# Message sums of two heads folded by GpSimd ahead of the output product of a graph network

## The chip, the cores and the metric

The kernel runs on one core of a Trainium2 chip, as one launch. The time is device time in microseconds (us), the median of three runs. PE is TensorE (the matrix engine), DVE VectorE, ACT ScalarE, POOL GpSimd, and SP the engine that only issues DMAs here. Each engine runs its own instructions in program order and waits on semaphores for the others.

## The reference, cut to what matters

A graph of 3125 nodes with 256 features and 50000 edges goes through two networks. The second has three layers of attention between the ends of each edge, and it is the end of each layer that is changed:

```python
Q = (h @ Wq.T + bq).reshape(-1, H, DH)          # H = 4 heads of DH = 64
K, V = ...                                      # the same
attn = softmax(einsum('ehd,egd->ehg', Q[src], K[tgt]) / sqrt(DH), axis=-1)
msg = einsum('ehg,egd->ehd', attn, V[tgt]).reshape(-1, 256)
msg = msg + Ee[et]                              # one of three rows by edge type
proj = msg @ Wo.T + bo
m = segment_sum(proj, src, n_nodes)
hidden = relu(layer_norm(hidden + m, ln_g, ln_b))
```

After three layers a two-layer network on the nodes is added to x, and that is the output. Everything is float32.

## The kernel before, in words

The sum over edges is taken before the product with Wo, since the product is linear: the edge pass of a layer adds up messages by source node, and the node stage multiplies the sums by Wo once per node.

The edges are sorted by windows of 16 source nodes and cut into tiles of 128. In the edge pass (`edges1`) POOL gathers key and value rows by indirect DMA, PE turns the keys, makes the scores and then the message sums, and DVE takes the softmax and adds each tile's sums into `acc1` in SBUF (L1366). `acc1` holds, for each of 25 blocks of 128 nodes and each of 4 heads, 128 partitions x 128 nodes. A head has only 64 dimensions: the two halves of the partitions hold two partial sums of the same 64 dimensions, which have still to be added.

The node stage (`middle` on each engine; after the third pass its place is taken by the last network) works on 13 pairs of blocks, the last pair with one block. For one pair, PE's `output` (L1818) turns the two blocks of the old hidden state (L1826), adds four products with Wo, one per head (L1829), and a product of edge-type counts with a small table (L1833), in one PSUM bank per pair. Each of the four products takes all 128 partitions of `acc1` against `wo`, whose 64 rows of the head are loaded twice, into both halves, so that the product itself adds the partial sums. The small table is the product of the type rows with Wo and the bias, made once per layer in PE's `opening` (L1842, L1843).

DVE takes mean and variance of a pair in `variance` (L1421 to L1434), ACT the root (L993), DVE the scales in `scales` (L1443 to L1449), ACT the norm (L1001); PE turns the normed block (`turn_block`, L1854), ACT applies gain, offset and relu (`turned`, L1012), and PE projects keys and values (L1698) and queries (L1708) of the next layer, which DVE adds biases to (L1306, L1313). The key/value product has one bank for all blocks. After the third layer PE does the two products of the last network instead (L1885, L1894), ACT its relu (L1050), DVE two sums (L1492, L1493), and POOL stores the output block (L810) from two buffers in turn.

The order is written out by hand. `opening` does the outputs of pairs 0 to 2 and the first turn. Then for pair p: for each of its blocks b, the turn of b + 1 and the projection of b; then the output of pair p + 3. DVE takes the variance of pair p + 2 at the even block of p, and its scales at the odd one. ACT's opening does the roots and norms of the first blocks ahead of its first `turned`. POOL in `middle` waits for the output of pair p (`mid["y"]`), clears the pair's part of `acc1` for the next layer (L797), and stores the pair's new hidden blocks (`put_hidden`, L751), each as ACT finishes it; the buffers of these are four. SP loads the weights near the end of the edge pass (`output_loads`), and the old hidden blocks four pairs ahead.

Of the kernel before, what the change touches and what calls it, by code (L numbers as in the profile page):

```python
# [26 lines left out]
P = 128  # L27
# [40 lines left out]
def gnn(nc, a, out):  # L68
    ctx = ExitStack()
    with ctx:  # L70
# [239 lines left out]
        wo = at(ring, 0, HEADS, HID)  # L310
        eeT = at(ring, 1024, HEADS, 4, parts=DH)
# [59 lines left out]


# [41 lines left out]
        def _(sp):  # L414
# [192 lines left out]
            def output_loads(l):  # L607

                after(e1["o_psum"], l * TILES + (TILES - 2 * GT))
                for z in range(2):  # L610
                    sp.dma_start(ring[DH * z:DH * (z + 1), 0:1024], lay("w_o", l)).then_inc(layer_loads, 16)
                sp.dma_start(ring[0:DH, 1024:1040], lay("e_T", l)).then_inc(layer_loads, 16)
                sp.dma_start(borow, lay("b_o", l)).then_inc(layer_loads, 16)
                load_old(l, 0)
                sp.dma_start(lng, lay("ln_g", l)).then_inc(layer_loads, 16)
                sp.dma_start(lnb, lay("ln_b", l)).then_inc(layer_loads, 16)
                after(e1["o_psum"], l * TILES + (TILES - GT))
                for p in range(1, OLD):
                    load_old(l, p)
# [35 lines left out]
        def _(pool):  # L655
# [136 lines left out]

            def middle(l):
                for p in range(PAIRS1):
                    pool.wait_ge(mid["y"], l * PAIRS1 + (p + 1))
                    hold(pool)
                    pool.memset(work[:, 2 * p * 512:(2 * p + len(live(p))) * 512], 0.0).then_inc(mid["clear"], 1)  # L797
                    for b in live(p):
                        put_hidden(l + 1, b)
# [5 lines left out]
            edges1(LAYERS - 1)  # L805


            for b in range(LIVE):
                pool.wait_ge(fin["o"], b + 1)
# [6 lines left out]
        def _(act_):  # L816
# [199 lines left out]
            def opening(l):  # L1016
# [7 lines left out]
                act_.wait_ge(layer_loads, (l + 1) * 96)  # L1024
# [37 lines left out]
        def _(v):  # L1062
# [393 lines left out]
            def middle(l):  # L1456
# [12 lines left out]
                v.wait_ge(mid["clear"], (l + 1) * PAIRS1 + 1)  # L1469
# [27 lines left out]
        def _(pe):  # L1497
# [320 lines left out]
            def output(l, p):  # L1818

                q, n = p % OLD, len(live(p))  # L1820
                pe.wait_ge(m_old[q], l * (32 * len(range(q, PAIRS1, OLD))) + 32 * (p // OLD + 1))
                hold(pe)
                for j, b in enumerate(live(p)):
# [4 lines left out]
                    for h in range(HEADS):  # L1828
                        mm(y, acc1[:, b, h, :], wo[:, h, :], start=False, stop=False)  # L1829
# [6 lines left out]
            def opening(l):  # L1836
                pe.wait_ge(layer_loads, (l + 1) * 96)
# [3 lines left out]
                for h in range(HEADS):  # L1841
                    mm(banks[7][0:4, 0:HID], eeT[:, h, :], wo[0:DH, h, :], start=h == 0, stop=False)  # L1842
# [128 lines left out]
```

## Time and profile before

| | |
|---|---|
| three runs | 4700.9, 4689.8, 4697.9 us; median 4697.9 |
| profiled execution | 4696.85 us, its span 4695.2 us |
| busy: PE, DVE, ACT, POOL | 81%, 70%, 26%, 63% of the span |
| node stages | 2629.8 to about 2792, 3594.6 to about 3755, 4553.6 to the end |
| chain that ended last | PE 47%, issue 12%, DVE 7%, DMA 6%, ACT 6%, POOL 4% |
| products with Wo, L1829 | 600 instructions, median 380 ns, spaced by about 228 ns |
| POOL in the node stages | 26 clearings (L797), stores L751 and L810 |
| mean of an L704 on POOL | 1012 and 1034 ns (two forms) |

The span runs from the first instruction to the last. A row of the order of time gives start, duration, engine, line, operation, what it writes and reads, and how many were merged; in brackets the idle time of the engine ahead of it and what ended it. Matmuls overlap: the durations of successive ones add up to more than the time they take, so the distance from one start to the next is what counts.

### The profile page before, as it was taken

The page shows a single profiled execution, that of the slowest core. Times are in us where ns is not written, and L with a number is a line of the kernel's source. Part 1 is how long each engine was busy: PE and PEld are TensorE (multiplying, and loading weights), DVE is VectorE, ACT ScalarE, POOL GpSimd, SP SyncE. Part 2 cuts the span into 40 slices and gives each one's busy share as a digit, 9 for nine tenths or more (in the row PEclk, how much of TensorE's full clock was granted, in tenths as well). Part 3 has the DMA queues.
Part 4 walks back from the last instruction along what each step waited for, and adds up shares of the span by engine and source line. Part 5 has one row for each costly group of instructions (what it writes and reads, how often), then busy time and mean ns, then how long its engine had stood idle before and what let it go on. Part 6 is the DMA issues. An engine that isn't in the chain of part 4 may idle for free.

```text
span 4695.2 us, 140120 instructions
## 1 busy us (share of the span) xinstructions
PE 3797.5 (81%) x36172; PEld 2923.0 (62%) x36173; DVE 3296.9 (70%) x9314; ACT 1239.0 (26%) x2644; POOL 2974.5 (63%) x3107
## 2 busy tenths in 40 slices
PE   5455447778778977888888888888888979999988
PEld 3222225556554445777777657777776567777777
DVE  9766636666665544888888538888886478888874
ACT  0111114444442122222222222222222222222223
POOL 4677767777772136777777227777774177777741
PEclk7666668777788989999999999999999999999999
DMA  9333337788742135666661236666622366666312
GB/s 389 92 118 118 115 94 140 146 142 142 141 82 55 62 105 163 164 180 168 168 169 34 74 112 168 180 168 166 171 66 53 106 163 176 171 170 173 93 34 69
DMA packets 625388, 621.89 MB, mean 132 GB/s; under 512 B 430446, under 2 KB 490270, under 8 KB 620544
## 3 DMA queue, kind: packets, MB, share of 16 engines
q0 software_dynamic: 196448, 443.25, 35.2%
q1 hardware_dynamic: 417600, 167.04, 15.1%
q10 hardware_dynamic: 11232, 10.23, 0.6%
q8 instruction: 60, 0.98, 0.1%
q14 instruction: 48, 0.39, 0.0%
HBM read 671.77 MB, written 123.01 MB: 169 GB/s over the span
## 4 chain that ended last, share of the span: by engine, by line
PE 47%; issue 12%; DVE 7%; DMA 6%; ACT 6%; POOL 4%; DVEq 1%; ACTq 1%; POOLq 0%; SPq 0%
PE bank L1779 16%; PE bank L1793 7%; ACT side L984 5%; PE bank L1775 5%; PE bank L1761 4%; DMA ring<-dst_rows,work 4%; POOL ring L725 4%; PE bank L1698 3%; DVE work L1342 3%; PE bank L1829 3%; PE bank L1708 2%; DMA work<-edge_records 1%; PE bank L1674 1%; PE bank L1833 1%; PE bank L1614 1%
## 5 line engine op out<-in xcount | busy, mean ns | idle before, releaser
L788 POOL DMA_INDIRECT ring<-kv_rows,work x1776 | 1772.0, 998 | 592.4 <-issue 458.4
L1779 PE MATMUL bank<-big,side 128*128 x7104 | 1059.5, 282 | 0.0
L1779 PEld LDWEIGHTS bank<-big,side 128*128 128x128 f32 x7104 | 936.9, 192 | 49.2
L725 POOL DMA_INDIRECT ring<-dst_rows,work x592 | 590.7, 998 | 191.7 <-issue 162.3
L1775 PE MATMUL bank<-neg,work 128*128 128x256 bf16 x1776 | 484.9, 273 | 223.3 <-ACT side L984 215.9
L1342 DVE TENSOR_REDUCE work<-bank 128x32 f32<-128x512 f32 x888 | 575.4, 683 | 54.3 <-PE bank L1779 52.9
L973 ACT ACTIVATE work<-work 128x64 f32<-128x64 f32 x444 | 114.0, 257 | 1676.5 <-DVE work L1353 1663.3
L1395 DVE TENSOR_TENSOR work<-bank,work 128x1024 f32<-128x1024 f32 x444 | 543.7, 1225 | 15.4
L1366 DVE TENSOR_TENSOR work<-work,bank 128x64 f32 x1776 | 393.0, 221 | 221.7 <-DVE work L1366 102.3
L1761 PE MATMUL bank<-ident,ring 128*128 128x128 f32 x3552 | 510.8, 282 | 46.8 <-DMA ring<-kv_rows,work 34.7
L1793 PE MATMUL bank<-work,ring 128*64 128x64 f32 x14208 | 514.1, 225 | 22.1 <-DVE work L1366 12.2
L1793 PEld LDWEIGHTS bank<-work,ring 128*64 128x64 f32 x14208 | 461.2, 138 | 84.2 <-issue 55.0
L984 ACT ACTIVATE side<-bank 128x512 f32<-128x512 f32 x888 | 482.6, 595 | 113.5 <-PE bank L1761 63.1
L1614 PE MATMUL bank<-big,work 96*128 x1184 | 397.7, 494 | 63.0 <-issue 27.1
L1761 PEld LDWEIGHTS bank<-ident,ring 128*128 128x128 f32 x3552 | 380.3, 141 | 102.5 <-DMA ring<-kv_rows,work 36.6
L1775 PEld LDWEIGHTS bank<-neg,work 128*128 128x128 bf16 x1776 | 176.2, 99 | 315.2 <-issue 315.2
L1614 PEld LDWEIGHTS bank<-big,work 96*128 96x128 f32 x1184 | 274.1, 243 | 120.2 <-issue 75.3
L1228 DVE TENSOR_TENSOR big<-big,bank 32x260 f32 x592 | 251.0, 424 | 117.2 <-DVE big L1228 111.1
L1239 DVE TENSOR_TENSOR work<-bank,ring 128x512 f32<-128x512 f32 x296 | 204.7, 692 | 169.8 <-DMA ring<-dst_rows,work 97.9
L704 POOL DMA_INDIRECT edge_records<-side,work x196 | 198.3, 1012 | 139.7 <-DVEq L1146 77.4
L1535 PE MATMUL bank<-work 128*128 128x208 bf16 x392 | 127.6, 345 | 165.8 <-DVE work L1081 165.8
L704 POOL DMA_INDIRECT edge_records<-ring,work x196 | 202.7, 1034 | 60.2 <-issue 57.2
(244 smaller groups left out, 4660.5 us busy)
## 6 DMA issues: line engine op xcount, KB each, us to landing
edge_records<-ring POOLq DMA_DIRECT2D x37, 1024.0 KB, 41.0
work<-edge_records SPq DMA_DIRECT2D x148, 256.0 KB
ring<-kv_rows,work POOLq DMA_INDIRECT x1776
kv_rows<-side SPq DMA_DIRECT2D x75, 256.0 KB, 2.0
work<-edge_packs SPq DMA_DIRECT2D x444, 40.0 KB
hiddenT<-ring POOLq DMA_DIRECT2D x75, 128.0 KB, 2.0
ring<-dst_rows,work POOLq DMA_INDIRECT x592
big<-big SPq DMA_DIRECT2D x36, 256.0 KB, 3.2
```

The source lines that it names most:

```text
L704: pool.indirect_dma_start(rect, bass.IndirectOffsetOnAxis(ap=slot[z][:, j:j + 1], axis=0), recc[z][:, j, :], None, bounds_check=all_rows, ...
L725: pool.indirect_dma_start(qg[t], None, qrows, bass.IndirectOffsetOnAxis(ap=rec[g][:, k, R_DST:R_DST + 1].bitcast(I32), axis=0), bounds_che ...
L788: pool.indirect_dma_start(kv[t], None, kvrows, bass.IndirectOffsetOnAxis(ap=index[g][:, k:k + 1].bitcast(I32), axis=0), bounds_check=live_ ...
L984: sc_.activation(kTh[z], banks[z][:, :], ACT.Copy).then_inc(e1["T"], 1)
L1342: v.tensor_reduce(sc[:, 2 * z:2 * z + 2, :], banks[2 + z][:, :].rearrange("p (k c n) -> p k c n", k=2, n=WIN), AX.X, ALU.max).then_inc(e1[ ...
L1366: v.tensor_tensor(sums, sums, sum_bank(g)[:, DH * k:DH * (k + 1)].rearrange("p (h n) -> p h n", n=WIN), ALU.add).then_inc(e1["added"], 1)
L1395: v.tensor_tensor(A[:, :, :, :], att[:, :, :].unsqueeze(3).broadcast_to([P, GT, 16, WIN]), pk[g][:, :, 0:WIN].unsqueeze(2).broadcast_to([P ...
L1614: t = mm(banks[2 + 2 * (g % 2) + z][:, HID * (k % 2):HID * (k % 2 + 1)], lh[g % 2][0:R_OH, P * k:P * (k + 1)], big[0:R_OH, bass.ds(ws[k], ...
L1761: t = nc.tensor.transpose(banks[z][:, HID * k + P * j:HID * k + P * (j + 1)], kv[g * GT + 2 * z + k][:, P * j:P * (j + 1)], ident[:, :])
L1775: mm(banks[2 + z][:, cs:cs + 16 * WIN], mk[g][:, P * k:P * (k + 1)], neg[:, :], start=True, stop=False)
L1779: m = mm(banks[2 + z][:, cs + 8 * WIN * j:cs + 8 * WIN * (j + 1)], kT[k][:, P * j:P * (j + 1)], q, start=False, stop=j == 1)
L1793: m = mm(sum_bank(g)[half:half + DH, DH * k:DH * (k + 1)], kv[g * GT + k][:, HID + DH * j:HID + DH * (j + 1)], A[:, k, HEADS * j:HEADS * ( ...
```

## The change

POOL adds the two halves of `acc1` before PE reads it, and puts two heads under each other on the partitions. For a pair of blocks it copies the upper half of the even heads (0 and 2) to the lower half of a scratch tile `turned`, and the lower half of the odd heads (1 and 3) to its upper half; then it adds `turned` to the lower half of the even heads, and to the upper half of the odd heads, writing both into the even heads' place in `acc1`. Each of the four instructions waits for the one before. Then 128 partitions hold 64 dimensions of an even head and 64 of the odd one after it, and `output` multiplies two of these with 128 rows of Wo in their natural order, in place of four.

`wo` is loaded once, 128 rows by 512, with one DMA in place of two; the type rows `eeT` are laid out the same way, so the table takes two products in place of four. POOL does the folds of pairs 0 to 3 in an `opening` when the edge pass's last sums are in, and the fold of pair p + 4 after the clearing of pair p (in the last layer: ahead of the store of the even block 2p). PE waits for a pair's fold before its output.

```diff
-        wo = at(ring, 0, HEADS, HID)
-        eeT = at(ring, 1024, HEADS, 4, parts=DH)
+        wo = at(ring, 0, HEADS // 2, HID)
+        eeT = at(ring, 1024, HEADS // 2, 4)
+        turned = ring[:, 512:1024].rearrange("p (b h n) -> p b h n", b=2, h=2)
+        FOLDS, LEAD = 4, 4
+        CLEARS = PAIRS1 * (FOLDS + 1)
+        def folded(l, p):
+            cleared = 0 if isinstance(l, int) else max(p + 1 - LEAD, 0)
+            return l * CLEARS + (1 + FOLDS * (p + 1) + cleared)
...
-                for z in range(2):
-                    sp.dma_start(ring[DH * z:DH * (z + 1), 0:1024], lay("w_o", l)).then_inc(layer_loads, 16)
-                sp.dma_start(ring[0:DH, 1024:1040], lay("e_T", l)).then_inc(layer_loads, 16)
+                sp.dma_start(ring[:, 0:512], lay("w_o", l)).then_inc(layer_loads, 16)
+                sp.dma_start(ring[:, 1024:1032], lay("e_T", l)).then_inc(layer_loads, 16)
...
+            def fold(l, p):
+                bs = slice(2 * p, 2 * p + len(live(p)))
+                low, high = slice(0, DH), slice(DH, P)
+                t = turned[:, 0:len(live(p)), :, :]
+                pool.tensor_copy(t[low], acc1[high, bs, 0::2, :]).then_inc(mid["clear"], 1)
+                pool.wait_ge(mid["clear"], folded(l, p) - 3)
+                hold(pool)
+                pool.tensor_copy(t[high], acc1[low, bs, 1::2, :]).then_inc(mid["clear"], 1)
+                pool.wait_ge(mid["clear"], folded(l, p) - 2)
+                hold(pool)
+                pool.tensor_tensor(acc1[low, bs, 0::2, :], acc1[low, bs, 0::2, :], t[low], ALU.add
+                                   ).then_inc(mid["clear"], 1)
+                pool.wait_ge(mid["clear"], folded(l, p) - 1)
+                hold(pool)
+                pool.tensor_tensor(acc1[high, bs, 0::2, :], acc1[high, bs, 1::2, :], t[high], ALU.add
+                                   ).then_inc(mid["clear"], 1)
+                pool.wait_ge(mid["clear"], folded(l, p))
+                hold(pool)
+            def opening(l):
+                pool.wait_ge(e1["added"], l * TILES + (TILES + 1))
+                hold(pool)
+                for p in range(LEAD):
+                    fold(l, p)
             def middle(l):
+                opening(l)
                 for p in range(PAIRS1):
                     pool.wait_ge(mid["y"], l * PAIRS1 + (p + 1))
                     hold(pool)
                     pool.memset(work[:, 2 * p * 512:(2 * p + len(live(p))) * 512], 0.0).then_inc(mid["clear"], 1)
+                    pool.wait_ge(mid["clear"], l * CLEARS + (1 + FOLDS * min(p + LEAD, PAIRS1) + (p + 1)))
+                    hold(pool)
+                    if p + LEAD < PAIRS1:
+                        fold(l, p + LEAD)
                     for b in live(p):
                         put_hidden(l + 1, b)
...
             edges1(LAYERS - 1)
+            opening(LAYERS - 1)
             for b in range(LIVE):
+                if b % 2 == 0 and b // 2 + LEAD < PAIRS1:
+                    fold(LAYERS - 1, b // 2 + LEAD)
                 pool.wait_ge(fin["o"], b + 1)
                 pool.dma_start(rows(out, b), fo[b % 2]).then_inc(f_out[b % 2], 16)
...
             def output(l, p):
+                pe.wait_ge(mid["clear"], folded(l, p))
...
-                    for h in range(HEADS):
-                        mm(y, acc1[:, b, h, :], wo[:, h, :], start=False, stop=False)
+                    for h in range(HEADS // 2):
+                        mm(y, acc1[:, b, 2 * h, :], wo[:, h, :], start=False, stop=False)
...
-                for h in range(HEADS):
-                    mm(banks[7][0:4, 0:HID], eeT[:, h, :], wo[0:DH, h, :], start=h == 0, stop=False)
+                for h in range(HEADS // 2):
+                    mm(banks[7][0:4, 0:HID], eeT[:, h, :], wo[:, h, :], start=h == 0, stop=False)
```

The waits for `layer_loads` count five loads in place of six, DVE's wait at the end of `middle` counts with CLEARS, and the host lays out `w_o` and `e_T` in the new order.

## Rows read from the trace of the kernel before

**Rows 1.** Busy time by stretch: length, each engine's busy time (instructions), granted clock, DMA
```profile
2652.10:2792.60 140.50, 129.91 (x779) 81.33 (x778) 60.95 (x224) 33.81 (x84) 24.68 (x37) 1.00 0.34 105
4576.50:4671.00 94.50, 93.06 (x509) 73.22 (x509) 40.89 (x198) 39.52 (x113) 10.34 (x19) 1.00 0.22 69
4671.00:4695.20 24.20, 12.76 (x72) 9.92 (x70) 7.15 (x27) 7.50 (x22) 3.23 (x6) 0.80 0.19 65
```

**Rows 2.** The chain that ended last, in one pair: start, duration, what
```profile
2705.33 0.81 issue
```

**Rows 3.** Order of time on PE, a pair of layer 1
```profile
2690.54 0.44 PE L1854 MATMUL bank<-ident,ring 128*128 128x128 f32 x2
...
2702.96 0.44 PE L1854 MATMUL bank<-ident,ring 128*128 128x128 f32 x2
...
2709.93 0.44 PE L1826 MATMUL bank<-ident,ring 128*128 128x128 f32 x2
2710.20 1.89 PE L1829 MATMUL bank<-ring,work 128*128 128x256 f32 x8
2712.02 0.69 PE L1833 MATMUL bank<-ring 4*128 4x256 f32 x2
```

**Rows 4.** Order of time on PE, the opening of layer 1
```profile
2629.77 3.57 PE L1842 MATMUL bank<-ring 64*4 64x256 f32 x8 [2.30 <-DVE work L1366]
...
2634.21 0.69 PE L1826 MATMUL bank<-ident,ring 128*128 128x128 f32 x2
...
2652.05 0.66 PE L1854 MATMUL bank<-ident,ring 128*128 128x128 f32 x4
```

**Rows 5.** Groups of POOL instructions by shape: busy us, mean ns | idle before
```profile
L766 POOL MEMSET big<- 64x512 f32 x24 | 13.0, 543 | 0.0
...
L675 POOL TENSOR_SCALAR_AFFINE_SELECT neg<-neg 128x256 bf16<-128x256 bf16 x1 | 0.5, 505 | 0.1
...
L663 POOL TENSOR_SCALAR_AFFINE_SELECT work<-work 128x128 bf16<-128x128 bf16 x1 | 0.3, 292 | 0.1
```

**Rows 6.** Order of time on DVE and POOL, at the start and in the preparation
```profile
6.72 0.36 DVE L1070 CAST work<-work 128x392 f32<-128x392 int32 x1
6.89 1.45 POOL L680 MEMSET ring<- 128x1456 f32 x1
7.12 1.43 DVE L1071 CAST work<-work 128x392 bf16<-128x392 f32 x1
...
176.35 6.43 DVE L1081 TENSOR_TENSOR work<-work 128x1456 bf16<-128x1456 bf16 x4 [0.57 <-DVE work L1143]
176.85 2.03 POOL L704 DMA_INDIRECT edge_records<-side,work  x1 [8.97 <-DVEq L1146]
```

**Rows 7.** Order of time on PE, a pair of the last layer
```profile
4606.33 0.44 PE L1854 MATMUL bank<-ident,ring 128*128 128x128 f32 x2
...
4607.49 1.03 PE L1894 MATMUL bank<-work,ring 128*128 128x256 f32 x4
...
4615.92 0.44 PE L1854 MATMUL bank<-ident,ring 128*128 128x128 f32 x2
```

**Rows 8.** The same pair on POOL, DVE and ACT
```profile
4609.74 0.54 POOL L810 DMA_DIRECT2D out<-side  x1 [6.34 <-DVE side L1493]
...
4610.27 0.16 DVE L1425 TENSOR_TENSOR ring<-ring 128x2 f32<-128x2 f32 x1 [0.15 <-DVE ring L1421]
...
4611.73 0.43 DVE L1493 TENSOR_TENSOR side<-side,ring 128x256 f32<-128x256 f32 x1
...
4613.06 0.16 DVE L1449 TENSOR_TENSOR ring<-ring 128x2 f32<-128x2 f32 x1
...
4613.38 0.56 ACT L1001 ACTIVATE ring<-bank,ring 128x256 f32<-128x256 f32 x1 [0.46 <-DVE ring L1449]
```

**Rows 9.** Order of time on POOL and ACT, a pair of layer 1
```profile
2705.51 0.97 POOL L797 MEMSET work<- 128x1024 f32 x1
...
2710.24 0.56 ACT L1001 ACTIVATE ring<-bank,ring 128x256 f32<-128x256 f32 x1 [1.12 <-DVE ring L1449]
```

More of the change, by code:

```diff
@@ L1023, in opening @@
                 root(l, 1)
-                act_.wait_ge(layer_loads, (l + 1) * 96)
+                act_.wait_ge(layer_loads, (l + 1) * 80)
             def following(l, b):
@@ L1468, in middle @@
                     put_q(l + 1, p)
-                v.wait_ge(mid["clear"], (l + 1) * PAIRS1 + 1)
+                v.wait_ge(mid["clear"], (l + 1) * CLEARS + 1)
                 hold(v)
@@ L1836, in opening @@
             def opening(l):
-                pe.wait_ge(layer_loads, (l + 1) * 96)
+                pe.wait_ge(layer_loads, (l + 1) * 80)
                 pe.wait_ge(e1["added"], l * TILES + (TILES + 1))
                 hold(pe)
-                for h in range(HEADS):
-                    mm(banks[7][0:4, 0:HID], eeT[:, h, :], wo[0:DH, h, :], start=h == 0, stop=False)
+                for h in range(HEADS // 2):
+                    mm(banks[7][0:4, 0:HID], eeT[:, h, :], wo[:, h, :], start=h == 0, stop=False)
                 mm(banks[7][0:4, 0:HID], ident[0:1, 0:4], borow, start=False, stop=True).then_inc(mid["eb_psum"], 1)
@@ L1956 @@
         "b_kv": np.concatenate([arr(L1_gnn_bk), arr(L1_gnn_bv)], 1),
-        "w_o": layers_T(L1_gnn_Wo).reshape(LAYERS, HEADS, DH, HID).transpose(0, 2, 1, 3).reshape(LAYERS * DH, -1),
-        "e_T": eT.reshape(LAYERS * DH, -1), "b_o": arr(L1_gnn_bo),
+        "w_o": layers_T(L1_gnn_Wo).reshape(LAYERS, 2, P, HID).transpose(0, 2, 1, 3).reshape(LAYERS * P, -1),
+        "e_T": eT.reshape(LAYERS, DH, 2, 2, 4).transpose(0, 3, 1, 2, 4).reshape(LAYERS * P, -1), "b_o": arr(L1_gnn_bo),
         "ln_g": by_dim(L1_gnn_ln_g), "ln_b": by_dim(L1_gnn_ln_b),
```

## The prediction

> **What bounds the kernel now.** I read the share of each engine first, then the chain that ended last, then the order of time on each engine for one pair of node blocks, and last the early rows in which VectorE and GpSimd get in each other's way. PE's share of the whole span averages stages with different limits, so only the stages that the change touches are read on: the node stage after each of the three edge passes. There PE is busy 129.9 of 140.5 us at full clock in the first, and 93.1 of 94.5 in the last [rows 1]. The chain agrees: it goes through a pair of blocks from PE piece to PE piece, the only gap being 0.81 us in which the second key/value product waits for DVE to empty bank 7 [rows 2]. So a product that goes from PE there shortens the time, as long as nothing else comes to be late.
>
> One pair takes 12.42 us in layers 1 and 2 (turn at 2690.54 to turn at 2702.96), and 5.45 of it are the two output blocks of L1826, L1829 and L1833, from 2709.93 to the next turn at 2702.96 + 12.42 = 2715.38 [rows 3]. In the last layer a pair with the same two output blocks takes 9.59 us (4606.33 to 4615.92) [rows 7].
>
> **The products.** The four products of a block are eight instructions (the product of float32 words is done in two), and from the first of them to L1833 it is 2712.02 - 2710.20 = 1.82 us [rows 3]. The change takes two of four, with the same 128 rows and 256 columns each, so 0.91 us a block. 25 blocks a layer are 6 in the opening (pairs 0 to 2) and 19 after it: 19 x 0.91 = 17.3 us a layer, if PE stays the bound. The bias product (L1842) goes from 8 to 4 instructions of 3.57 us in all [rows 4], so it saves some 1.8 us of PE, which waits for the first fold anyway. One weight DMA less on SP's queue is worth nothing: these loads are issued some 10 us ahead of their use.
>
> **The fold.** POOL gets four instructions a pair, each on 64 partitions x 512 words (the last pair: 256), each waiting for the one before. No copy and no sum on POOL stands in the trace. Below, the nearest row is its clearing of 64x512, 0.543 us, which reads nothing. Above: the selection, which reads and writes, takes 0.292 us for 128 elements a partition and 0.505 for 256 [rows 5], 1.66 ns for each more; at 512 a copy is then 0.505 + 256 x 1.66 ns = 0.93 us. Its reading is 0.93 - 0.54 = 0.39 us of that, and a sum with a second stream 0.93 + 0.39 = 1.32 us. The idle time ahead of a selection that waits for the one before it is 0.1 us [rows 5]; with the semaphore instruction between them I count 0.15. So a fold F is between 4 x 0.54 + 0.6 = 2.8 us and 2 x 0.93 + 2 x 1.32 + 0.6 = 5.1 us. I take copies at 0.70 and sums at 1.20, nearer to the upper rows since these read: F = 4.4 us.
>
> The Trainium skill (GPSIMD Engine Reference, 3.1 Elementwise) gives 4497 ns for a two-input sum of 2048 elements on that engine; a quarter, an estimate from that page, is 1.12 us. No row of this trace shows one. By it F would be 4.2 us and the sum some 2 us lower.
>
> **POOL's queue.** In the middle stage POOL clears a pair (0.97 us), folds the pair four ahead, and issues two stores of 0.54 us: 6.5 us of a period of 10.6, so it isn't full. A fold is asked for some two pairs before PE needs it. The store of the next even block stands behind the fold; its block has four buffers, so that costs nothing. In the last layer the even output store stands behind a fold too; VectorE needs that buffer again a whole pair later.
>
> **Who shares POOL's way to memory.** Early in this trace the two engines hold each other up. A DVE cast of 392 elements takes 0.36 us (L1070), and 1.43 us (L1071) when POOL's clearing of 1.45 us has started 0.2 us ahead of it: it ends at 8.55, 0.2 us after that clearing [rows 6]. In the other direction: L1081 on DVE, which reads two operands from SBUF, runs four times from 176.35 at 1.6 us each, and POOL's L704, which reads its index from SBUF and takes about 1.0 us on the average, takes 2.03 us there: it ends at 178.88, 0.9 us after the first L1081 [rows 6]. So the two exclude each other for a whole instruction where both want that way. Nothing of the kind slows the node stages now: POOL only clears and issues there. A fold, though, reads SBUF all through, and DVE's statistics (L1425 to L1434, L1443 to L1449) and L1493 nearly all take two operands from SBUF. No row shows a POOL sum beside them; at the least it costs nothing, at the most every step waits out one POOL instruction.
>
> The Trainium skill (SBUF — State Buffer, Who interferes with whom) states that a DVE instruction with two SBUF inputs contends with a GpSimd instruction that reads SBUF, and that whoever came second blocks fully. By that page every fold instruction would hold DVE, and the sum would be the one below; the first rival is the sum without a hold.
>
> I take the hold as real, with one DVE step slipping into each of POOL's gaps, and follow it.
>
> *Last layer.* POOL's store of the odd block is at 4609.74, so the fold starts at about 4610.4; DVE's statistics of the next pair start at 4610.27, the same moment, in every pair, as both follow from L1493 [rows 8]. Unheld, DVE goes from L1425 at 4610.27 to the end of L1449 at 4613.22 [rows 8]. Held, with 0 at the fold's start: copies to 0.9 and 1.8, sums to 3.2 and 4.6, the variance steps at 0, 0.9, 1.8 and 3.2; L1493 follows at 4.6 and L1449 ends 1.49 us later, at 6.1 instead of 2.8. That is F - 1.1 = 3.3 us late. Is there cover? The next turn (4615.92) needs the norm that ends at 4613.94, 2.0 us of slack [rows 7, 8], of which the shorter output takes 1.82. The loop from L1894's end (4607.49 + 1.03 = 4608.52) over DVE and ACT to the norm's end is 5.42 us, a semaphore 0.1, and 2.19 from the turn (4606.33) to L1894's end: 7.7 us, against PE's 9.59 - 1.82 = 7.77. So a hold comes out in full: 7.7 + 3.3 = 11.0 us a pair, 1.4 more than now. Folds run beside pairs 0 to 8; pair 0 I put to the opening. 8 x 1.4 = +11.3 us, and pair 9 with its one block gives 0.9 back: +10.4 us.
>
> *Layers 1 and 2.* The clearing at 2705.51 puts the fold beside the statistics here too, but there is slack. The norm that waits for L1449 starts at 2710.24 [rows 9], and its result is needed by the second turn of the next pair, some 2 us after the first at 2715.38. Held, the variance ends some 3.2 us later and the scales 3.0; with PE's period at 10.6 the norm is still ready 2 us ahead. What repeats here is norm (0.71), the ACT pass L1012 (0.81), the store (0.6), the clearing (1.07), the fold, the last variance step (0.15) and the way to the end of the scales (1.85): 5.2 + F = 9.6 us, under 10.6. So 17.3 us each, 34.6 for the two. It is no longer covered from F = 5.4.
>
> *Openings.* DVE's last sum lets PE go at 2629.77, and the first turn is at 2652.05 [rows 4]. Fold 0 ends at 2629.7 + 4.4 = 2634.1, just where the first output starts now (2634.21) [rows 4]. The three outputs lose 6 x 0.91, so PE would be done at about 2646.6, 5 us earlier; but DVE's first statistics now fall beside folds 2, 3 and 4, and ACT's first pass stands behind the second root: between 2 us earlier and 1 us later than now. I take 1 us earlier: 3 us over three layers.
>
> **The sum.** -34.6 + 10.4 - 3.0 = -27.2 us, against the profiled execution's own 4696.85 us (span 4695.2 and 1.65 around it), 1 us under the median of 4697.9: 4669.6, say 4670 us. With F at 2.8: last layer about -2, openings -9, 4651; at 5.1: last layer +16, openings +3, 4681.
>
> **Rivals.**
> (1) *Nobody is held.* DVE's small steps win the way to memory whenever they ask, or don't need it. Then all 57 blocks count, 51.9 us, and the openings 5 each: 4696.85 - 67 = 4630 us. For it: no row shows a DVE sum of two operands held up by POOL. Against it: the held cast, and the held L704 [rows 6].
> (2) *The clock falls.* PE would wait 3 us of every 11 in the last layer, and several us at the end of each opening. In the last 24.2 us now PE is busy 12.8 us and the granted clock is 0.80, a mean of the two levels 2.4 and 1.2 GHz [rows 1]. If the last layer falls to the lower one, the 2.19 us of PE in the loop double: 8 x 2.2 = 18 us lost again, 4688. Against it: PE would still work 70% of the time there, against 53% in that tail.
> (3) *POOL is the bound, slower than before.* If the copies across partition halves or the sums are far slower than the selection's slope says, then in the middle the loop of 5.2 + F passes 12.42 at F = 7.2, and the last layer is at 6.6 + F. At F = 7: middle -2 x 9.5 x 0.2 = -4, last layer 8 x 4.0 - 0.9 = +31, third fold ready at 21 + 3.6 = 24.6 against 22.3 us now and held steps on top, +9 over the openings: 4733 us. It decides for slower from about F = 6, where middle -23, last layer +23 and openings +5 cancel. For it: no row of such an instruction at all. Against: the selection's price [rows 5].
> That the products don't halve is out: the instructions' shapes don't change.
>
> **Chances.** Forecast 0.58, (1) 0.18, (2) 0.12, (3) 0.12. A measurement of this kernel tells some 0.2% (9.4 us) from nothing. Faster by more: the forecast and (1) and a little of (2), 0.77; within: most of (2), 0.11; slower: 0.12. The range goes from 4634, near (1), to 4692, over (2) and the start of (3).
>
> **What would show it.** L1829 at 300 executions in place of 600, at the same spacing. Middle pairs at 10.6 us. In the last layer, L1425 to L1449 stretched, with ends that fall on POOL's, and pairs of about 11 us: if they are 7.8, rival (1) is right; if the granted clock there is below 1, (2). A fold of more than 5.4 us, start to start, makes the middle pairs longer than 10.6 and the prediction wrong on its largest term.

## The result, and the profile after

| | before | after |
|---|---|---|
| median of the runs compared | 4696.7 us (4 runs, 4689.8 to 4700.9) | 4665.2 us (4 runs, 4664.5 to 4665.6) |
| profiled execution, its span | 4696.85, 4695.2 us | 4664.48, 4662.7 us |

The ratio is 0.9934, interval 0.9920 to 0.9949: the change takes off 0.5 to 0.8%, and 4665 stands 5 us under the forecast of 4670. But the sum of the forecast came out because its terms were wrong in opposite directions. This table sets the terms beside what the two profiled executions show. An opening is counted from the first table product (L1842, after: L1885) to the first turn (L1854, after: L1897); the rest of a node stage from there to the last turn. A pair is counted from its first turn to that of the next; the first pair of a stage starts where the opening ends.

| term | forecast | measured |
|---|---|---|
| three openings | -3.0 | 22.28, 22.83, 22.88 to 25.35, 25.33, 25.29: **+8.0** |
| layers 1 and 2 after the opening | -34.6 | 131.6 to 117.2, twice: **-28.8** |
| last layer after the opening | +10.4 | 102.5 to 95.5: **-7.0** |
| everything else (edge passes, start, tail) | 0 | **-4.7** |
| sum | -27.2 | -32.5 |

The last line but one is no effect of the change that could be shown: over the twelve profiles of this study the first node stage began anywhere between 2621 and 2632 us, whichever way the node stage was written. So the stages are compared, and 5 us of a total explain nothing.

The groups of instructions by shape, first of all (busy us, mean ns | idle before). The products stand at 300 in place of 600, and the fold's instructions have prices now:

```profile
L1872 PE MATMUL bank<-ring,work 128*128 128x256 f32 x300 | 93.1, 441 | 0.0
...
L812 POOL TENSOR_TENSOR work<-work,ring 64x512 f32<-64x512 f32 x36 | 45.3, 1257 | 6.6 <-POOL ring L809 6.6
...
L806 POOL COPY ring<-work 64x512 f32<-64x512 f32 x36 | 21.9, 609 | 57.2 <-DVE work L1408 52.6 <-POOL work L832 2.7 <-POOL work L816 1.7
```

**Layers 1 and 2.** The order of time on PE in a pair of layer 1 answers to [rows 3]: the first turn, the products of the second output block, the next pair's first turn.

```profile
2685.93 0.44 PE L1897 MATMUL bank<-ident,ring 128*128 128x128 f32 x2
...
2695.03 1.03 PE L1872 MATMUL bank<-ring,work 128*128 128x256 f32 x4
2695.99 0.69 PE L1876 MATMUL bank<-ring 4*128 4x256 f32 x2
2696.62 0.44 PE L1897 MATMUL bank<-ident,ring 128*128 128x128 f32 x2
```

From turn to turn it is 10.69 us where it was 12.42. The four product instructions of a block take 0.96 us, start to next line, where eight took 1.82, and no fold holds PE up. On POOL the same pair (compare [rows 9]) shows the clearing, the fold, and room behind it:

```profile
2699.21 0.95 POOL L832 MEMSET work<- 128x1024 f32 x1
2700.33 0.61 POOL L806 COPY ring<-work 64x512 f32<-64x512 f32 x1 [0.17 <-POOL work L832]
...
2703.34 1.27 POOL L816 TENSOR_TENSOR work<-work,ring 64x512 f32<-64x512 f32 x1 [0.18 <-POOL work L812]
2705.34 0.56 POOL L759 DMA_DIRECT2D hiddenT<-ring  x1 [0.73 <-POOL work L816]
```

**The opening.** PE's order of time, which answers to [rows 4]:

```profile
2625.25 1.87 PE L1885 MATMUL bank<-ring 128*4 128x256 f32 x4 [2.07 <-DVE work L1408]
...
2629.79 0.66 PE L1869 MATMUL bank<-ident,ring 128*128 128x128 f32 x2 [1.73 <-POOL work L816]
2630.24 1.91 PE L1872 MATMUL bank<-ring,work 128*128 128x256 f32 x4
...
2650.60 1.11 PE L1897 MATMUL bank<-ident,ring 128*128 128x128 f32 x4
```

PE waits 1.73 us for the first fold, and then four product instructions need 1.84 us (2630.24 to 2632.08), almost twice their 0.96. The table of stretches (length, busy us of PE, PEld, DVE, ACT, POOL, then granted clock, DMA) says why:

```profile
2625.20:2630.00 4.80, 3.01 (x7) 0.70 (x8) 0.00 (x0) 0.37 (x1) 4.01 (x5) 0.50 0.88 284
2630.00:2640.00 10.00, 10.00 (x24) 5.72 (x23) 2.83 (x10) 0.00 (x0) 8.39 (x10) 0.50 0.14 36
2640.00:2650.60 10.60, 10.60 (x26) 5.99 (x25) 7.58 (x23) 2.71 (x5) 7.25 (x7) 0.50 0.00 0
2650.60:2656.00 5.40, 4.75 (x10) 2.21 (x10) 0.00 (x0) 2.42 (x6) 2.46 (x4) 0.50 0.14 49
2656.00:2775.00 119.00, 109.39 (x682) 64.13 (x681) 74.38 (x223) 31.45 (x78) 50.74 (x66) 1.00 0.38 121
```

The granted clock is 0.50, the lower level of 1.2 GHz, for 30 us, though PE works without a gap from 2630 to 2650. Before the change it was 0.50 only at first:

```profile
2629.80:2634.20 4.40, 4.40 (x10) 0.90 (x10) 0.00 (x0) 0.00 (x0) 0.00 (x0) 0.50 0.87 284
2634.20:2638.40 4.20, 4.20 (x13) 3.03 (x12) 0.00 (x0) 0.37 (x1) 0.00 (x0) 0.63 0.13 26
2638.40:2652.10 13.70, 13.70 (x62) 9.59 (x61) 5.37 (x32) 2.71 (x5) 0.96 (x1) 1.00 0.06 19
```

**The last layer.** One pair on DVE, which answers to [rows 8], and the fold beside it on POOL:

```profile
4576.56 0.16 DVE L1467 TENSOR_TENSOR ring<-ring 128x2 f32<-128x2 f32 x1 [0.15 <-DVE ring L1463]
...
4577.48 0.60 DVE L1473 TENSOR_SCALAR ring<-ring 128x2 f32<-128x2 f32 x1
...
4578.31 1.20 DVE L1476 TENSOR_TENSOR ring<-ring 128x2 f32<-128x2 f32 x1
...
4579.87 1.34 DVE L1535 TENSOR_TENSOR side<-side,ring 128x256 f32<-128x256 f32 x1
...
4582.11 0.16 DVE L1491 TENSOR_TENSOR ring<-ring 128x2 f32<-128x2 f32 x1
```

```profile
4576.63 0.65 POOL L806 COPY ring<-work 64x512 f32<-64x512 f32 x1
4577.44 0.61 POOL L809 COPY ring<-work 64x512 f32<-64x512 f32 x1 [0.16 <-POOL ring L806]
4578.23 1.25 POOL L812 TENSOR_TENSOR work<-work,ring 64x512 f32<-64x512 f32 x1 [0.19 <-POOL ring L809]
4579.66 1.27 POOL L816 TENSOR_TENSOR work<-work,ring 64x512 f32<-64x512 f32 x1 [0.18 <-POOL work L812]
```

The hold is there: L1476 works on two words a partition, takes 0.16 us elsewhere and 1.20 here, and ends at 4579.51, with the sum beside it (4579.48); L1535, 0.43 us elsewhere, takes 1.34. From L1467 to the end of L1491 it is 5.7 us, against 2.95 before [rows 8]: 2.8 us late. Yet the pairs are not longer than before the change. PE goes on:

```profile
4581.42 0.44 PE L1897 MATMUL bank<-ident,ring 128*128 128x128 f32 x2
...
4583.45 0.38 PE L1897 MATMUL bank<-ident,ring 128*128 128x128 f32 x2
4584.34 1.13 PE L1928 MATMUL bank<-ring,work 128*128 128x128 f32 x8 [0.51 <-ACT ring L1092]
```

The norm that follows L1491 feeds the second of these turns, at 4583.45, and it doesn't wait. The hold comes through one step later, by ACT's queue:

```profile
4582.42 0.56 ACT L1043 ACTIVATE ring<-bank,ring 128x256 f32<-128x256 f32 x1 [1.33 <-DVE ring L1491]
4582.89 0.80 ACT L1054 ACTIVATE ring<-bank,ring 128x128 f32<-128x128 f32 x2
4583.57 0.63 ACT L1092 ACTIVATE ring<-bank,ring 128x128 f32<-128x128 f32 x2
```

The norm (L1043) waits for the late scales, the two passes behind it wait with it, and the next product of PE (L1928) waits 0.51 us for the second of them; one pair earlier it waited 0.81 us. Eight pairs average 8.60 us, where they took 9.59 [rows 7] and 11.0 was forecast.

### The profile page after: what moved, and what is told of

It reads as the page before. It is cut to its first block, busy times and chain, and to the rows that moved or that the text cites. A ratio compares the mean times of both kernels' runs of the same rounds, so it can differ in the third digit from the quotient of the medians.

```text
span 4662.7 us, 139992 instructions
## 1 busy us (share of the span) xinstructions
PE 3736.8 (80%) x35860; PEld 2865.1 (61%) x35861; DVE 3353.8 (72%) x9314; ACT 1241.5 (27%) x2644; POOL 3116.6 (67%) x3263
## 4 chain that ended last, share of the span: by engine, by line
PE 44%; issue 13%; DVE 8%; DMA 8%; ACT 6%; POOL 5%; DVEq 1%; ACTq 1%; POOLq 0%; SPq 0%
PE bank L1821 15%; PE bank L1835 7%; ACT side L1026 6%; PE bank L1817 5%; DMA ring<-dst_rows,work 5%; POOL ring L733 4%; PE bank L1803 4%; DVE work L1384 3%; PE bank L1740 3%; PE bank L1750 2%; PE bank L1872 2%; DMA work<-edge_records 1%; PE bank L1716 1%; PE bank L1876 1%; DVE bank L1392 1%
## 5 line engine op out<-in xcount | busy, mean ns | idle before, releaser
L1656 PE MATMUL bank<-big,work 96*128 x1184 | 381.8, 478 | 59.9 <-issue 28.6
L1270 DVE TENSOR_TENSOR big<-big,bank 32x260 f32 x592 | 251.1, 424 | 117.2 <-DVE big L1270 111.1
L1656 PEld LDWEIGHTS bank<-big,work 96*128 96x128 f32 x1184 | 264.0, 234 | 113.8 <-issue 71.5
```

What stands on the lines that cost most here:

```text
L1656: t = mm(banks[2 + 2 * (g % 2) + z][:, HID * (k % 2):HID * (k % 2 + 1)], lh[g % 2][0:R_OH, P * k:P * (k + 1)], big[0:R_OH, bass.ds(ws[k], ...
```

## The experiments

Two questions are open. *The openings:* why does the clock stay low? One theory is the wait of 1.73 us for the first fold; its rival is the product mix itself, with half of the 128-row products gone. *The last layer:* is DVE held by POOL's reading of SBUF, and is that all that parts 8.60 us a pair from the 7.77 of PE's work?

**Idle products where the wait is.** Two products (128x128 by 256) into a bank that nobody reads, between the table product and the first output.

```diff
                 mm(banks[7][0:4, 0:HID], ident[0:1, 0:4], borow, start=False, stop=True).then_inc(...)
+                idle_products(2)
                 for p in range(3):
                     output(l, p)
```

> Two idle products (128x128 by 128x256, float32, into bank 0, which nobody reads then) stand on PE between the table product and the first output of each layer, where PE waits 1.7 us for the first fold. In the changed kernel an opening, from the first table product to the first turn, lasts 25.3 us, all of it at a granted clock of 0.50. Theory W (the wait for the fold keeps the clock down): with the wait filled the clock rises some 8 us after the start as in the kernel before, the opening falls to about 20 us and the first pair gains 2 us: 3 x 7 = 20 us, 4645 us. Theory P (the wait doesn't matter; it is that each block has fewer products): the clock stays at 0.50 through the opening, which lasts 25.3 to 25.6 us: 4665 us.

Measured: 4652.6 us, ratio 0.9908 (0.9885 to 0.9932); openings 18.83, 18.81, 19.23. Windows of the first opening:

```profile
2624.80:2630.00 5.20, 5.17 (x13) 2.30 (x14) 0.00 (x0) 0.37 (x1) 4.33 (x5) 0.50 0.82 263
2630.00:2636.00 6.00, 6.00 (x23) 3.60 (x21) 1.30 (x3) 0.00 (x0) 5.06 (x6) 0.83 0.11 20
...
2643.60:2652.00 8.40, 4.76 (x10) 2.03 (x10) 4.50 (x16) 3.09 (x8) 5.50 (x8) 0.62 0.04 16
```

With more work for PE in that place the clock rises about 7 us after the start of the table product (6 in the other two layers), much as it did before the change. The 4645 us of theory W were missed all the same: the first pair takes 16.59 us in place of 13.95, and PE's order of time shows the new waits:

```profile
2643.66 0.90 PE L1902 MATMUL bank<-ident,ring 128*128 128x128 f32 x4 [1.77 <-ACT ring L1043]
2648.06 3.75 PE L1740 MATMUL bank<-ring 128*128 128x512 f32 x4 [3.50 <-ACT ring L1054]
```

A PE that is done early meets DVE's statistics, held by the third to fifth fold, ACT behind them, and then a clock that has dropped again.

**More products instead.** The folds and the wait stay; each opening block gets its two products a second time, into a bank that nobody reads.

```diff
+                    if extra:
+                        for h in range(HEADS // 2):
+                            mm(banks[0][:, 0:HID], acc1[:, b, 2 * h, :], wo[:, h, :], start=h == 0, stop=h == 1)
```

> In the openings only, each of the six blocks gets two further products of its folded sums with Wo, into bank 0, which nobody reads then; PE has as many products there as before the change, and still waits 1.7 us for the first fold. Theory P (fewer products per block keep the clock down): the clock rises some 8 us after the start, and the opening lasts about 24 us, its own blocks at 2.7 us again; the first pair is back at full clock and gains 2 us: 3 x 3 = 9 us faster than the changed kernel, 4656 us. Theory W (the wait for the fold): the clock stays at 0.50 and the opening is 6 x 1.8 = 11 us longer, 36 us: 4665 + 33 = 4698 us.

Measured: 4655.2 us, ratio 0.9912 (0.9894 to 0.9929). The openings are 25.14, 23.17 and 22.91, with a wait as before, and the clock does rise: in layer 1 it is 0.50 up to 2636 and 0.96 from there to 2642, some 13 us after the table product (some 9 in the other two layers), and the first pairs run at full speed (11.93, 12.27, 8.96 us in place of 13.95, 13.96, 12.03). So the wait alone doesn't keep the clock down, and neither does the halved table product, which is halved here too. The 4656 us of theory P were met.

**No folds at all.** POOL only raises the semaphore; the halves aren't added.

```diff
-                pool.tensor_copy(t[low], acc1[high, bs, 0::2, :]).then_inc(mid["clear"], 1)
...
+                for _ in range(FOLDS):
+                    pool.sem_inc(mid["clear"], 1)
```

> POOL's four fold instructions are left out and only their semaphore is raised, so the halves are not added; PE has its two products a block. This is the gain with the folds at no cost. Openings: no wait for fold 0, the clock up after some 8 us, 6 blocks at 1.9 to 3.4 us: about 19 us in place of 25.3, first pair 12 in place of 14. Middle pairs stay at 10.69 us, since PE bounds them; last-layer pairs go from 8.6 to 7.86 us. Sum against the changed kernel: 3 x 8 + 8 x 0.75 = 30 us faster, 4635 us. A rival in which the middle pairs are also slowed by folds would show pairs under 10.6 us there and some 2 us more.

Measured: 4656.0 us, ratio 0.9924 (0.9908 to 0.9941); openings 23.57. The clock didn't rise, and there the expectation (openings of 19 us, 4635 us) was wrong. Windows:

```profile
2624.40:2630.00 5.60, 5.56 (x13) 2.45 (x14) 0.00 (x0) 0.37 (x1) 0.00 (x0) 0.50 0.73 237
2630.00:2640.00 10.00, 10.00 (x25) 5.56 (x23) 2.68 (x16) 2.17 (x4) 0.96 (x1) 0.50 0.12 33
2640.00:2648.00 8.00, 8.00 (x18) 4.40 (x18) 2.68 (x16) 0.54 (x2) 0.00 (x0) 0.50 0.00 0
```

PE works from the table product to the first turn without a wait, and the clock stays at the lower level. Beside the kernel before, PE's work differs only in that half of the products are gone. In the other two layers it is 0.50 through the whole opening as well. So the halved mix is enough to keep a clock that is down from rising within the opening, and the wait adds the other 1.8 us (25.35 - 23.57). Besides, the middle pairs are 10.69 us here too, so in layers 1 and 2 the folds cost nothing; and the last layer's pairs are 7.86, so there they cost 0.74 a pair.

**Folds, and four products.** Each of the two products is done twice, and counted twice in the result.

```diff
-                    for h in range(HEADS // 2):
+                    for h in (0, 1, 0, 1):
                         mm(y, acc1[:, b, 2 * h, :], wo[:, h, :], start=False, stop=False)
```

> All folds stay, but PE does each of the two products of a block twice (the output counts them twice), so it has as many products as before the change. If PE is what bounds the middle, pairs there are back at 12.4 us. In the last layer DVE is 2.8 us late with its scales while PE is 1.8 us longer: the late scales are then covered, and pairs are 9.6 us, as in the kernel before. Openings 23 to 25 us, as with the extra products there. Sum: as the kernel before, 4695 to 4705 us: the folds would cost nothing where PE has this much work. Rival (the hold is a cost of its own beside PE): last-layer pairs over 10.2 us.

Measured: 4702.6 us, ratio 1.0010 (0.9999 to 1.0022). Middle pairs 12.42 and last-layer pairs 9.59, to the hundredth as before the change; openings 25.1, 25.3 and 24.8. So the folds by themselves cost the pairs nothing. In the openings they do, though not by their wait: the first output starts 4.54 us after the table product, against 4.44 before the change, since the table product is shorter. But the clock is up only some 13 us after the table product (0.50 to 2640, 0.97 from 2640 to 2650), where it took some 8 us before the change, and so the openings are 2 to 3 us longer than then. They are as long as the changed kernel's, with six blocks' worth of products more.

**The last layer's fold behind the even store**, so that it starts after the variance and not beside it.

```diff
-                if b % 2 == 0 and b // 2 + LEAD < PAIRS1:
-                    fold(LAYERS - 1, b // 2 + LEAD)
                 pool.wait_ge(fin["o"], b + 1)
                 pool.dma_start(rows(out, b), fo[b % 2]).then_inc(f_out[b % 2], 16)
+                if b % 2 == 0 and b // 2 + LEAD < PAIRS1:
+                    fold(LAYERS - 1, b // 2 + LEAD)
```

> In the last layer the fold of pair p + 4 stands behind the store of the even block 2p in place of ahead of it; nothing else moves. Theory H (folds hold DVE's statistics and L1535 because they start together): the fold now falls into DVE's wait for the odd block's product, L1475, L1476 and L1535 go back to 0.17, 0.16 and 0.43 us, and pairs of the last layer fall from about 8.6 to 7.8 us: 8 x 0.8 = 6 us, 4659 us. Rival (the pair is bound by something else, such as POOL's queue or PE and ACT's alternation): pairs stay at 8.6 us, 4665 us.

Measured: 4668.9 us, ratio 0.9934 (0.9916 to 0.9951), no different from the changed kernel. The expected 4659 us were missed. The pairs did become shorter, 8.15 us in place of 8.60 and not 7.8, which is 3.6 us over eight; the first node stage of the profiled execution began 6.5 us later than the changed kernel's, which is more than that. L1467 to L1476 now take 0.15 to 0.17 us each. Instead L1491 meets POOL's first copy (0.60 us), and one sum of the odd block POOL's last one, which runs from 4582.82 to 4584.09:

```profile
4579.84 0.60 DVE L1491 TENSOR_TENSOR ring<-ring 128x2 f32<-128x2 f32 x1
4583.20 0.42 DVE L1534 TENSOR_TENSOR side<-bank,side 128x256 f32<-128x256 f32 x1 [2.76 <-PE bank L1937]
4583.66 0.71 DVE L1535 TENSOR_TENSOR side<-side,ring 128x256 f32<-128x256 f32 x1
```

**Four clearings in place of the fold**, of 64x512 words of the scratch tile each; nothing is added. POOL writes there and reads nothing.

```diff
-                pool.tensor_copy(t[low], acc1[high, bs, 0::2, :]).then_inc(mid["clear"], 1)
+                pool.memset(t[low], 0.0).then_inc(mid["clear"], 1)
...
```

> POOL's copies and sums are replaced by clearings of the scratch tile of the same 64x512 shape, 0.54 us each, so POOL writes but reads nothing; the halves are not added, which is left out. A fold then takes 2.8 us in place of 4.4. Theory R (DVE is held because the fold reads SBUF): the statistics show no stretched instruction, last-layer pairs are 7.8 us, 4658 us or, with the first fold 1.6 us earlier in each opening, 4653. Rival (any POOL instruction holds DVE, read or not): L1467 to L1476 are still stretched, to some 0.5 us each, and pairs are about 8.2 us.

Measured: 4660.8 us, ratio 0.9920 (0.9904 to 0.9937); last-layer pairs 7.86, openings 23.6 at 0.50, as with no folds. The median is 3 us over the 4658 of theory R, which the noise doesn't tell from it. Two of POOL's clearings, and DVE's steps on two words beside them:

```profile
4571.94 0.52 POOL L806 MEMSET ring<- 64x512 f32 x1
4572.61 0.52 POOL L809 MEMSET ring<- 64x512 f32 x1 [0.15 <-POOL ring L806]
```

```profile
4572.24 0.16 DVE L1469 TENSOR_TENSOR ring<-ring 128x2 f32<-128x2 f32 x1
...
4572.58 0.58 DVE L1473 TENSOR_SCALAR ring<-ring 128x2 f32<-128x2 f32 x1
```

L1469, with two operands in SBUF, starts inside the first clearing and takes its 0.16 us; L1476 of the changed kernel, of the same form, started inside a sum and took 1.20. So a clearing leaves this form alone, and holds only one step of another form (L1473, 0.58). The clearings are also shorter than a fold (0.52 us each), so the pair's 7.86 shows that the hold is gone, while it is the rows that show what held.

The Trainium skill (SBUF — State Buffer, Who interferes with whom) has a DVE instruction with two SBUF inputs contend with a GpSimd instruction that reads SBUF, and the later one blocked. These rows agree: 1.20 us inside POOL's sum, 0.16 inside its clearing; and L1534, whose one operand comes from a PSUM bank, keeps its 0.42 us inside a sum (4583.20 in the run above).

**Idle products ahead of the opening as well**: eight ahead of the last tile's messages, four ahead of the table product, six behind it.

```diff
+                idle_products(8)
                 messages(TILES - GT, GROUPS - 1, RING - 1)
...
+                idle_products(4)
                 pe.wait_ge(e1["added"], l * TILES + (TILES + 1))
```

> Idle products (128x128 by 128x256 into bank 0, which nobody reads then) fill all of PE's waits around the end of each edge pass: eight ahead of the last message products (4.2 us of wait), four ahead of the table product (2.1 us), six behind it (the wait for fold 0). Theory: the granted clock falls in the first of these waits, so it now stays at 1.00 into the node stage; openings are then bound by fold 0 and by DVE's held statistics, not by PE, some 18 us, and the pair after them still waits for DVE and ACT as with the filled single wait (18.8 + 16.6 us from the first table product to the turn of the second pair there): 35 us, and about 4650 us. If the clock rather comes down by the products' kind, whatever PE does ahead, the opening stays at 25 us and the time at 4665.

Measured: 4650.8 us, ratio 0.9907 (0.9891 to 0.9924). The time is the expected one, but the clock stayed up in one opening of three. In layer 1 the opening is 17.03 us at a granted clock of 1.00 from 2620 to 2640; its first pair grows to 15.84, with PE waiting 3.09 us for ACT's L1054, so what this opening wins, its first pair gives back in part. In the other two layers the openings are 21.08 and 21.00 us: the clock is 1.00 when they begin and falls in their midst, in a stretch in which PE is busy throughout. In layer 2 PE had been busy for 9.07 of the 10 us before (3573 to 3583); in layer 1 it was busy for 8.75 of 10 (2630 to 2640), and the clock stayed. The second half of the opening of layer 2:

```profile
3583.00:3588.00 5.00, 5.00 (x15) 2.96 (x14) 3.04 (x10) 1.49 (x2) 4.13 (x6) 0.60 0.13 44
3588.00:3594.00 6.00, 6.00 (x14) 3.16 (x12) 5.14 (x15) 1.22 (x3) 4.99 (x6) 0.50 0.00 0
```

The program is the same in the three openings, so the mix of products alone does not settle the level.

**A version that puts the three together.** The two idle products; the last layer's fold behind the even store; and the fourth fold of an opening, with what stands behind it in POOL's queue, only after DVE's second statistics.

```diff
                 for p in range(LEAD):
+                    if p == 3:
+                        pool.wait_ge(mid["stat"], l * PAIRS1 + 2)
+                        hold(pool)
                     fold(l, p)
```

> Three steps on the changed kernel: the wait for fold 0 filled with two idle products, folds 3 and 4 of each opening only after DVE's scales of pairs 0 and 1 (POOL waits for them), and the last layer's fold behind the even store. With the first alone an opening and the pair after it take 18.8 + 16.6 us, since DVE's second statistics stand beside folds 3 and 4 and PE waits 3.5 us and drops to the lower clock again. Theory H: with these folds out of the way DVE and ACT are 3 to 4 us earlier, PE doesn't wait long, the clock stays up: 17 + 12 = 29 us, 3 x 6 = 19 us under the filled kernel's 4652, and 4 us in the last layer: about 4630 us. Rival (the first pair is late for the ACT table or the queue order, not the folds): 35 us stay, 4648 us.

Measured: 4641.9 us (4639.7 to 4642.4), ratio 0.9889 (0.9873 to 0.9906): openings 17.46, 17.44, 17.15, last pairs 8.15. It misses its 4630 by 12. The first pairs are 14.07 and not 12, since PE still waits for ACT in the first of them, and the clock drops to 0.79 there (2643.8 to 2650):

```profile
2646.39 2.80 PE L1743 MATMUL bank<-ring 128*128 128x512 f32 x4 [1.61 <-ACT ring L1057]
```

**The same with idle products ahead**, 8, 4 and 6; and, on the same chip, **the kernel before with idle products alone**, 8, 4 and 2.

> The changed kernel with idle products 8, 4 and 6 around the table product, the fourth fold of an opening behind VectorE's second statistics, and the last layer's fold behind the even store. Beside the version with two idle products in one place (4641.9): if the early rise of the clock carries through the opening, the openings are 17 us and the first pairs 12 to 14, 4640, no difference that can be told; if the longer work ahead holds the clock up through the first pair too (12 us in place of 14), 4634; if the idle products delay the real ones, 4645.

> The kernel before, with idle products alone (128x128 by 256 into a bank that nobody reads): eight ahead of the last tile's message sums, four ahead of the table product and two behind it, as in the kernel with the change that had 8, 4 and 6. It separates what idle products bring by themselves from what they bring to the change. Theory: the openings of the kernel before run 8 us at 1.2 GHz before the clock rises, so idle products can save at most about 4 us an opening: 22.3 to 18.5 us, all three -12 us or less, 4685 to 4692 beside 4697. If they bring 15 us or more here as they did to the changed kernel, then the change had no part in the lost openings, and the gain of that kernel over this one is what the change is worth. If they bring nothing, the clock's stay at 1.2 GHz was the change's doing alone.

Measured: the version 4635.1 us (4631.9 to 4643.4), ratio 0.9864 (0.9847 to 0.9880), the best of the study; openings 16.99, first pairs 11.92, 11.92 and 9.70, as in the expectation's case that the clock stays up through the first pair (4634). The kernel before with idle products 4686.9 us (4681.6 to 4692.7), ratio 0.9971 (0.9959 to 0.9984); openings 19.57, the time within the expected 4685 to 4692. The opening of layer 1, of the version and then of the kernel before with idle products:

```profile
2627.41:2635.00 7.59, 7.37 (x32) 4.52 (x32) 0.00 (x0) 0.37 (x1) 6.33 (x8) 1.00 0.55 172
2635.00:2644.40 9.40, 8.15 (x35) 4.87 (x35) 5.93 (x26) 2.52 (x5) 4.88 (x5) 1.00 0.11 30
```

```profile
2627.03:2630.00 2.97, 2.97 (x13) 1.25 (x14) 0.00 (x0) 0.37 (x1) 0.00 (x0) 1.00 0.96 370
2630.00:2646.60 16.60, 16.60 (x75) 11.59 (x73) 5.38 (x32) 2.71 (x5) 0.96 (x1) 1.00 0.15 33
```

At full clock on both sides the folded openings are the shorter ones, 16.99 against 19.57. The kernel before gains 15 us by its median, with an interval from 7 to 19, and 9.3 of them stand in its openings (2.7, 3.3 and 3.3), which is the part that the expectation put at 12 or less; behind the openings its node stages are unchanged, to 0.1 us, so the rest is no effect that could be shown. The changed kernel's openings became 25.0 us shorter in all (16.9 with the idle products alone, where two of them lost the clock). Of the 25.0, the kernel before wins 9.3 too; 8.0 are what the change had lost there, and the remaining 7.7 are what the folded openings, with the fourth fold moved, are shorter at full clock (three times 2.6). The two medians of this batch are 52 us apart, with the folds, the mended order and four idle products a layer as the difference; the change as it was made shows 31.

## Why the prediction was right, and where it was wrong

**The fold: right.** F was put at 4.4 us, start to start it is 4.41 in the opening of layer 1 (2625.30 to 2629.71), from copies of 0.61 us (0.70 taken) and sums of 1.26 (1.20); that the sum is so close is in part luck, as the two errors go opposite ways. The Trainium skill (GPSIMD Engine Reference, 3.1 Elementwise) gave 1.12 us a sum by the quarter that was worked out from it, an estimate; the rows decide for 1.26. Rival (3), POOL as the bound, needed F near 6.

**The middle pairs: right in the pair, 6 us too good in the sum.** 10.69 us a pair (10.6 forecast), with a product saving of 0.86 us a block in place of 0.91. With that, nine pairs and the single block give 9 x 1.73 + 0.87 = 16.4 a layer. The other 2.0 us are lost in the first pair, which starts at half clock and takes 13.95 us and not 11.9; so 14.4.

**The hold: right, and its price wrong.** DVE is held by POOL's reading, 2.8 us a pair where 3.3 was worked out. The step that failed is "the next turn (4615.92) needs the norm that ends at 4613.94". That is the first turn of a pair, and the norm of the next even block is turned by the second, 2.03 us later in the changed kernel (4581.42, 4583.45). What reaches PE is the 0.51 to 0.81 us that it waits behind ACT's late norm, a path that the prediction didn't follow; the forecast's own loop with this slack, 7.7 + 2.8 - 2.0 = 8.5 us, comes near the measured 8.60, but the rows show the other path. The term was +10.4 and should have been -7.0: eight pairs gave 7.9 back, the first pair took 1.3 (12.03 us in place of 10.69, its start at half clock), and the end gave 0.4. Rival (1) forecast 7.8 a pair for the case that nobody is held; the measured 8.60 is neither that nor 11.0, and without folds it is 7.86. Of these 0.74, putting the fold behind the even store takes away 0.45.

**The openings: wrong by 11 us, through the clock.** Forecast was 1 us shorter each, by an order of time in which six blocks lose 0.91 us. The step that failed is "The three outputs lose 6 x 0.91": it kept PE's durations of the second half, which ran at full clock before the change (1.00 from 2638.40 to 2652.10). With half of the products the clock stayed at 1.2 GHz to the end of the opening. Rival (2) had the lower clock and the wrong place: it looked at PE's waits, in the last layer, where the clock was 1.00 (4564 to 4640), and at the end of the openings, but not at the stretch in which the clock had yet to rise. The experiments show two contributions: the halved mix alone, entered at the lower level, keeps it there (no folds: 23.57 us, no wait), and the wait for fold 0 adds 1.8. That the wait would be short was forecast rightly: the first output starts 4.54 us after the table product, 4.44 before the change.

**The sum: 4670 against 4665** by compensation, which is luck: last layer 17 us better than forecast, openings 11 and middle layers 6 worse, and 4.7 us of drift that the change can't be shown to have made.

What stays open: which feature of PE's work the clock follows. More products in the wait and more products in the outputs raised it, and work ahead of the table product kept it up at the start, but they differ in several ways at once, and these runs don't tell these apart. With the work ahead, the same program kept the clock in one opening and lost it in two.

## What to carry to other kernels

Work that is taken from an engine whose clock has still to rise may be paid back at half speed: read the granted clock stretch by stretch, and cost a shortened opening at the lower level too. Before a late result is charged in full, follow it to the very instruction that reads it, by block and not by line, since two turns on one line can have 2 us of slack between them. Sums given to POOL are free where the engine that shares its reading has slack, and they are best started behind that engine's short steps, not beside them.

## What the runs showed of the hardware that was not expected

- PE worked from 2624.4 to 2648.0 us without a wait, and the granted clock stayed at 0.50 all through, in this layer and in the two others (no folds). With two idle products of 128x128 by 256 behind the table product it rose 6 to 7 us after the start. With idle products ahead it was 1.00 at the start; in two of three openings it then fell to 0.50 in a stretch in which PE was busy all the time (layer 2, 3583.00 to 3594.00), and with the fourth fold moved as well it stayed at 1.00 in all three.
- DVE steps on two words a partition, 0.16 us alone, took 0.6 to 1.2 us beside POOL's copies and sums. The hold lasted as long as what was left of the POOL instruction, however small the step: 4579.51 is the end of L1476, 4579.48 that of the sum beside it.
- A POOL clearing, which only writes, still held one form: a DVE TENSOR_SCALAR of 128x2 took 0.58 to 0.60 us beside it (L1473 of that kernel) in seven of the eight pairs with a clearing beside it; two-operand steps of the same shape that start inside a clearing took 0.15 to 0.16.
- A copy from one half of the partitions to the other cost POOL 0.61 us for 64x512 words, hardly more than clearing them (0.543 [rows 5]); the two-operand sum cost twice that.
